# Attention slots of a gated cross-attention and mixture-of-experts block, laid out anew

## The chip, the cores and the metric

The kernel runs on one core of one Trainium2 chip. The metric is the device time of one execution in microseconds. Three runs of the kernel before took 846.04, 846.54 and 847.44 us; their median is 846.54. A further execution was taken with a profile: 843.13 us, with a span of 841.0 us from its first to its last instruction. All rows below are from that execution.

## The reference

A batch of 4 sequences of 1024 tokens (4096 tokens, 256 features) goes through a block of two halves, all in float32:

```python
x = x + tanh(g_xattn) * xattn(layernorm(x), ctx, mask)   # 8 heads of 64, 154 context rows per sequence
x = x + tanh(g_ffn)   * ffn(layernorm(x))
# xattn: q = x Wq; k, v = ctx Wk, ctx Wv; softmax(q k^T / 8, masked) v, then Wo and b_o
# ffn:   scores = sigmoid(x gate_w^T); sc = scores + e_bias
#        8 groups of 4 experts; a group counts the sum of its two best sc; the best 4 groups stay
#        the best 6 of their experts are taken; weights = scores / sum * 2.5
#        sum over the 6 of weight * relu(x up^T)^2 down^T   (inner width 128)
#        plus a shared expert of inner width 512 for every token
```

## The kernel before, in words

Five engines run their own instruction streams and meet at semaphores: TensorE (PE), VectorE (DVE), ScalarE (ACT), GpSimd (POOL) and the DMA queue of SyncE (SP). The order within each stream is written out by hand.

After a short stage that makes keys and values of the context, the tokens are worked in 32 tiles of 128. The attention loop runs over slots T = 0 to 34, and each engine has its own version of it. A slot works on several tiles at once: the scores of tile T, the transposed probabilities and head outputs of tile T-2, the output projection of tile T-3, the queries of tile T+1. Every four tiles make a block of the router: after norm_out (second layer norm, at T % 4 == 2) TensorE transposes the normed block and makes the logits (T % 4 == 3), VectorE finds groups and experts, TensorE ranks the chosen tokens per expert (`ranks`), VectorE turns the ranks into row numbers (`router_slots`) and weights. Where the text says r0, r1, r2, r3, it means slots with T % 4 of 0, 1, 2, 3.

TensorE's slot (L1250 to L1279) is: scores, probs_t part 0, in r1 ranks, in r3 normed_2_t, attn_out, probs_t parts 1 and 2, queries, in r3 logits, heads_out, in r3 logits_t, normed_1_t for tile T+2. The scores of a tile lie in three PSUM banks with 3, 2 and 3 heads. Two heads of bank 1 come from different halves of the rows, and the second of them waits for the first (`s_half`, L1116 and L1121).

ScalarE's slot (L546 to L567) saves PSUM results to SBUF and makes the exponentials, bank by bank, each bank after its maximum. The eight exponentials of a tile are 8 instructions on L497, each with a read of its sum. A bank can be written by the next slot's scores after its exponentials (`bank_free`, L1089).

VectorE's slot (L883 to L912) is: three maxima (one per bank), normalise of the tile before in the slots of DVE_NORM, statistics of later tiles (T < 6), residual of tile T-3 with its statistics, norm_in of tile T+2, router work by T % 4, and invert (reciprocal of the sums). The router work is: r1 router_slots; r2 norm_out, whose gaps between dependent instructions carry the weights of the block before; r3 router_groups; r0 router_select.

POOL's slot (L424 to L432) is: from T = 11 on six scatters, then normalise(T) unless VectorE does it (from T = 10 on, T % 4 of 2 and 3 are VectorE's), then in the first eight slots additions of a bias. A scatter (L418) is an indirect DMA that writes 128 token rows into the expert-sorted buffer in DRAM; six of them serve one tile, 192 serve all, and the first of a block waits for `s_slot`. After each a small memset (L412) follows. Scatters left over when the slots are done run on after the loop.

When all scatters have landed, the expert stage starts: SP loads 224 tiles of sorted rows, TensorE, ScalarE and VectorE compute the experts, and POOL scatters the results (L441), 224 of them, paced one by one. The shared expert's matmuls fill TensorE between the attention loop and the expert stage.

## Time and profile before

| | |
|---|---|
| median of three runs | 846.54 us |
| profiled execution | 843.13 us, span 841.0 us |
| PE, PEld busy | 733.2 us (87%), 626.1 us (74%) |
| POOL busy | 652.8 us (78%) |
| DVE busy | 530.0 us (63%) |
| ACT busy | 417.7 us (50%) |
| mean granted TensorE clock | 0.935 |
| POOL between 150 and 350 us | 172.6 of 200 us busy |
| PE between 150 and 350 us | 179.3 of 200 us busy |

PE is TensorE's matmuls, PEld its weight loads, which overlap them. Busy time is a union of the instructions' spans; L412 is line 412 of the kernel. A wait in square brackets behind a row is idle time of that engine just before the instruction, and the instruction that ended it; "issue" stands where no other engine was waited for.

### The profile page before, as it was taken

The numbers are of one execution on the slowest core, as the hardware profiler recorded it, in microseconds if no ns is written. First come the engines' busy times: TensorE is split into PE (matmuls) and PEld (weight loads), VectorE is DVE, ScalarE is ACT, GpSimd is POOL, SyncE is SP. The second block draws the span as 40 slices with busy tenths as digits, with TensorE's granted clock in tenths as the row PEclk, the third lists the DMA queues.
The fourth block names the chain that finished last, engine by engine and source line by source line (L and its number), as shares of the span: only waits on it lengthen the run. The fifth ranks groups of instructions, "written<-read, shape, count | busy, mean of one in ns | idle before, by whom it ended". The sixth has DMA issues, their size and how long they took to land.

```text
span 841.0 us, 17905 instructions
## 1 busy us (share of the span) xinstructions
PE 733.2 (87%) x5420; PEld 626.1 (74%) x5420; DVE 530.0 (63%) x1744; ACT 417.7 (50%) x1251; POOL 652.8 (78%) x903
## 2 busy tenths in 40 slices
PE   5979999989898989889898499998798989898777
PEld 4868888868787878766547488987687979777665
DVE  1765576868687776845722155665666858685673
ACT  1366656646455555425222377645465636556420
POOL 1264436798989898988888288888888888888884
PEclk9999999999898989899999699999888989898987
DMA  9900001422222222527283566667888979897754
GB/s 307 318 2 2 2 2 62 152 85 76 81 76 78 80 76 75 183 88 282 99 286 116 145 182 201 191 190 242 268 272 264 292 250 296 247 292 251 242 202 132
DMA packets 77663, 140.55 MB, mean 167 GB/s; under 512 B 13686, under 2 KB 60033, under 8 KB 77056
## 3 DMA queue, kind: packets, MB, share of 16 engines
q1 hardware_dynamic: 50896, 63.26, 24.7%
q0 software_dynamic: 19968, 52.34, 16.8%
q10 hardware_dynamic: 6704, 23.80, 9.0%
q8 instruction: 45, 0.74, 0.4%
q14 instruction: 50, 0.41, 0.2%
HBM read 73.80 MB, written 69.73 MB: 171 GB/s over the span
## 4 chain that ended last, share of the span: by engine, by line
POOL 44%; PE 25%; DVE 10%; issue 10%; DVEq 5%; DMA 3%; ACT 2%; ACTq 0%; SPq 0%; POOLq 0%
POOL token_parts L441 22%; POOL bias_o L412 12%; POOL routed_rows L418 10%; PE ps L1163 4%; PE ps L1152 4%; PE ps L1054 3%; PE ps L1139 2%; PE ps L1104 2%; PE ps L1075 2%; PE ps L1351 2%; PE ps L1066 1%; DVEq L731 1%; DVE nmax L707 1%; DVEq L722 1%; PE ps L1366 1%
## 5 line engine op out<-in xcount | busy, mean ns | idle before, releaser
L412 POOL MEMSET bias_o<- 128x320 bf16 x416 | 164.1, 394 | 0.1
L1351 PEld LDWEIGHTS ps<-att 128*128 128x128 f32 x896 | 127.6, 207 | 47.4 <-ACT att L581 36.0
L1351 PE MATMUL ps<-att 128*128 128x128 f32 x896 | 129.6, 292 | 33.3 <-ACT att L594 33.3
L418 POOL DMA_INDIRECT routed_rows<-x_n,slots x120 | 124.3, 1036 | 25.0 <-issue 19.7
L581 ACT ACTIVATE att<-ps 128x512 f32<-128x512 f32 x112 | 66.9, 597 | 150.2 <-PE ps L1339 92.4
L441 POOL DMA_INDIRECT token_parts<-hid,place x112 | 112.9, 1008 | 32.6 <-issue 17.9
L1366 PE MATMUL ps<-big,att 128*128 x448 | 121.3, 395 | 2.3 <-DVE att L980 2.2
L1366 PEld LDWEIGHTS ps<-big,att 128*128 128x128 f32 x448 | 79.8, 199 | 10.1 <-issue 3.4
L1339 PE MATMUL ps<-cst,mid 128*128 128x128 f32 x448 | 72.0, 286 | 13.6 <-DMA mid<-routed_rows 13.6
L594 ACT ACTIVATE att<-big 128x256 f32 x224 | 80.2, 409 | 0.6 <-issue 0.2
L497 ACT ACTIVATE att<-ps,nmax 128x154 f32<-128x154 f32 x176 | 65.8, 406 | 29.1 <-DVE nmax L707 29.1
L507 ACT ACTIVATE att<-ps 128x512 f32<-128x512 f32 (+1 forms) x96 | 48.1, 552 | 49.8 <-PE ps L1139 49.5
L1152 PE MATMUL ps<-att,big 128*64 128x128 f32 x1024 | 64.5, 276 | 7.0 <-DVE x_all L721 6.6
L1163 PE MATMUL ps<-hid,big 128*128 128x256 f32 x256 | 69.6, 421 | 0.0
L401 POOL TENSOR_TENSOR att<-att,rsum 128x1232 f32<-128x1232 f32 x14 | 31.4, 2245 | 49.1 <-DVE rsum L712 49.1
L1339 PEld LDWEIGHTS ps<-cst,mid 128*128 128x128 f32 x448 | 56.7, 150 | 14.4 <-issue 13.8
L1152 PEld LDWEIGHTS ps<-att,big 128*64 128x64 f32 x1024 | 56.3, 137 | 12.4 <-DVE x_all L721 8.2
L707 DVE TENSOR_REDUCE nmax<-ps 128x3 f32<-128x462 f32 (+1 forms) x96 | 49.3, 570 | 21.6 <-PE ps L1104 21.5
L1054 PE MATMUL ps<-x1t,hid 128*128 128x128 f32 x512 | 62.6, 275 | 0.0
L1054 PEld LDWEIGHTS ps<-x1t,hid 128*128 128x128 f32 x512 | 59.7, 192 | 0.3 <-issue 0.3
L1163 PEld LDWEIGHTS ps<-hid,big 128*128 128x128 f32 x256 | 51.6, 212 | 7.5 <-issue 0.5
L418 POOL DMA_INDIRECT routed_rows<-big,slots x48 | 51.0, 1062 | 7.9 <-issue 7.9
(239 smaller groups left out, 1474.2 us busy)
## 6 DMA issues: line engine op xcount, KB each, us to landing
mid<-routed_rows SPq DMA_DIRECT2D x224, 138.0 KB
big<-token_parts ACTq DMA_DIRECT2D x19, 768.0 KB, 5.6
x_n<-token_parts ACTq DMA_DIRECT2D x9, 768.0 KB
routed_rows<-pad_row SPq DMA_DIRECT2D x1, 4416.0 KB, 22.1
routed_rows<-pad_row SPq DMA_DIRECT2D x32, 138.0 KB, 3.1
big<-in_x SPq DMA_DIRECT2D x4, 1024.0 KB, 16.0
big<-in_w_moe SPq DMA_DIRECT2D x2, 2048.0 KB, 9.1
big<-in_w_moe SPq DMA_DIRECT2D x1, 4096.0 KB, 14.1
```

Of the source, the lines that this page charges most:

```text
L412: nc.gpsimd.memset(bias_o[:].bitcast(BF16)[:, 0:PAUSE], 0.0).then_inc(s_pause, 1)
L418: nc.gpsimd.indirect_dma_start(rows, bass.IndirectOffsetOnAxis(ap=slots[:, t, k:k + 1], axis=0), normed(t), None).then_inc(s_sca[t // TB % ...
L441: nc.gpsimd.indirect_dma_start(parts, bass.IndirectOffsetOnAxis(ap=place[:, p // 2 % 8, p % 2 * 2 + j:p % 2 * 2 + j + 1], axis=0), y_sb[p ...
L497: ins = A.activation(prob[T % 3][:, h * JP:h * JP + J], ps[:, q, i * J:(i + 1) * J], ACT.Exp, bias=nmax[:, T % 2, h:h + 1], accum_out=esum ...
L581: A.activation(xt[:, p % 2, :], ps[:, p % 2, :], ACT.Copy).then_inc(s_xts, 1)
L594: ins = A.activation(w_up[p % 2][:, j, :], w_exp[:, bass.ds(e, 1), 0:256].rearrange("p a n -> p (a n)"), ACT.Copy)
L1054: ins = M(ps[:, 6, m * P:(m + 1) * P], wq[:, c, m * P:(m + 1) * P], x1t[:, c, :], start=c == 0, stop=c == KC - 1, skip_group_check=True)
L1152: ins = M(ps[h % 2 * DH:(h % 2 + 1) * DH, 7, h // 2 * P:(h // 2 + 1) * P], v_all[b][:, at:at + DH], prob_t[:, c * P:(c + 1) * P], start=c ...
L1163: ins = M(ps[:, 7, 0:D], att_t[:, m * P:(m + 1) * P], wo[:, m, :], start=m == 0, stop=m == MC - 1, skip_group_check=True)
L1339: ins = nc.tensor.transpose(ps[:, p % 2, j * 256 + c * P:j * 256 + (c + 1) * P], ring[:, p % 6, j, c * P:(c + 1) * P], ident)
L1351: ins = M(ps[:, 2 + p % 2, j * P:(j + 1) * P], w_up[p % 2][:, j, c * P:(c + 1) * P], xt[:, p % 2, j * 256 + c * P:j * 256 + (c + 1) * P], ...
L1366: ins = M(ps[:, 6 + p % 2, j * D:(j + 1) * D], h_t[:, p % 2, j * P:(j + 1) * P], w_exp[:, bass.ds(e, 1), 256:512].rearrange("p a n -> p (a ...
```

## The change

The order of the slot changes on four engines. TensorE puts normed_1_t (now for tile T+1) straight behind the scores, writes bank 1 last, and holds back one head of the scores (`last_head`) until after attn_out and ranks; it waits there for the first maximum of the tile. The self-wait `s_half` goes. Semaphores are merged, so that a slot has six increments. ScalarE and VectorE take the banks in the order 0, 2, 1; the third maximum and its exponentials come later in the slot. VectorE starts r0 with router_groups and r1 with the selection of experts, both ahead of the maxima; the weights of a block are no longer made in the gaps of norm_out but in r1 behind invert, from expert numbers that the selection now leaves behind. POOL starts to scatter in slot 10 with five scatters in r0 and r1 and six in r2 and r3.

```diff
 POOL
-                if T >= 11:
-                    for i in range(sent, sent + TOPK):
+                if T >= FIRST_SCATTER:                      # FIRST_SCATTER = 10
+                    n = 5 if T % 4 < 2 else 6
+                    for i in range(sent, sent + n):
                         scatter(i)
-                    sent += TOPK
+                    sent += n
 ScalarE
-            def exps(T, q):
-                act.wait_ge(s_max, 3 * T + q + 1)
-                if q == 0 and T >= 3:
-                    act.wait_ge(s_ptp, 2 * T - 4)
+            def exps(T, i):
+                q = BANK_ORDER[i]                           # BANK_ORDER = (0, 2, 1)
+                act.wait_ge(s_max, 3 * T + i + 1)
+                if i == 0 and T >= 3:
+                    act.wait_ge(s_last, T)
...
                     exps(T, 1)
-                    exps(T, 2)
                 if 2 <= T < NT + 2:
                     save_prob_t(T - 2, 1)
                     save_prob_t(T - 2, 2)
+                if T < NT:
+                    exps(T, 2)
                 if T + 1 < NT:
                     save_q(T + 1)
 VectorE
-            def maxima(T, q):
-                if q == 0:
-                    dve.wait_ge(s_sc, T + 1)
+            def maxima(T, i):
+                q = BANK_ORDER[i]
+                if i == 0:
+                    dve.wait_ge(s_sc, T + 2)
+                if i == 2:
+                    dve.wait_ge(s_last, T + 1)
...
# router_select is cut in two; at the end of router_select_experts:
+                V.scalar_tensor_tensor(number, iota_e.unsqueeze(1).broadcast_to([P, TB, NE]), 1.0, sel[:], ALU.add, ALU.mult)
+                dve.drain()
+                for i in range(TB):
+                    V.max(numbers[:, i, :], number[:, i, :])
+                dve.drain()
# the two products hot and picked move from router_slots to the head of router_weights,
# and norm_out loses all instructions of the weights (L734 to L758)
             for T in range(NT + 3):
+                r, b = T % 4, (T - 8) // 4
+                if r == 0 and T >= 8:
+                    router_groups(b)
+                if r == 1 and T >= 9:
+                    router_select_experts(b)
                 if T < NT:
-                    for q in range(3):
-                        maxima(T, q)
-                if T - 1 in DVE_NORM:
-                    dve.drain()
-                    normalise(T - 1)
+                    maxima(T, 0)
+                    maxima(T, 1)
                 if T < 6:
                     stats(8 + 4 * T)
...
                 if T >= 3:
                     residual(T - 3)
+                if T < NT:
+                    maxima(T, 2)
                 if T + 2 < NT:
                     norm_in(T + 2)
-                if T % 4 == 1 and T >= 9:
-                    router_slots((T - 9) // 4)
+                if T - 1 in DVE_NORM:
+                    normalise(T - 1)
+                if r == 0 and T >= 8:
+                    router_select_groups(b)
+                if r == 1 and T >= 9:
+                    router_slots(b)
+                if T < NT:
+                    invert(T)
+                if r == 1 and T >= 9:
+                    router_weights(b)
                 if T == NT + 2:
                     V.memset(x_n2c[:, :, R_BASE:ROW], 0.0)
-                if T % 4 == 2 and T >= 6:
+                if r == 2 and T >= 6:
                     norm_out((T - 6) // 4)
-                if T % 4 == 3 and T >= 7:
-                    router_groups((T - 7) // 4)
-                if T % 4 == 0 and T >= 8:
-                    router_select((T - 8) // 4)
-                if T < NT:
-                    invert(T)
 TensorE
             def scores(T):
                 b = T // (NT // NB)
+                bank_free(T, 0)
+                mask_row(b, 0)
+                bank_free(T, 1)
+                mask_row(b, 2)
                 pe.wait_ge(s_q, T + 1)
-                bank_free(T, 1)
+                for m in range(3):
+                    head(b, m, 0)
+                    head(b, m + 1, 1)
+                bank_free(T, 2)
                 mask_row(b, 1)
-                bank_free(T, 2)
-                mask_row(b, 0)
-                mask_row(b, 2)
-                head(b, 0, 0)
-                head(b, 0, 1).then_inc(s_half, 1)
...
-                pe.wait_ge(s_half, T + 1)
-                head(b, 3, 0).then_inc(s_sc, 1)
+                ins = head(b, 0, 1)
+                if T + 1 == NT:
+                    ins.then_inc(s_sc, 1)
+
+            def last_head(T):
+                pe.wait_ge(s_max, 3 * T + 1)
+                ins = head(T // (NT // NB), 3, 0)
+                if T < 2:
+                    ins.then_inc(s_last, 1)
...
                 if T < NT:
                     scores(T)
+                    if T + 1 < NT:
+                        normed_1_t(T + 1)
...
                     probs_t(T - 2, 0)
-                if T % 4 == 1 and T >= 9:
-                    ranks((T - 9) // 4)
...
                 if T >= 3:
                     attn_out(T - 3)
+                if T % 4 == 1 and T >= 9:
+                    ranks((T - 9) // 4)
+                if T < NT:
+                    last_head(T)
...
-                if T + 2 < NT:
-                    normed_1_t(T + 2)
```

## Rows read from the trace of the kernel before

**Rows 1.** The page's chain that ended last: share of the span by engine.

```profile
POOL 44%; PE 25%; DVE 10%; issue 10%; DVEq 5%; DMA 3%; ACT 2%; ACTq 0%; SPq 0%; POOLq 0%
```

**Rows 2.** Source line L418, the scatters: durations min/median/max in ns, first and last start.

```profile
L418 POOL DMA_INDIRECT routed_rows<-x_n,slots x120: 966/966/1937, 132.7 to 430.9; - x120
...
L418 POOL DMA_INDIRECT routed_rows<-att,slots x24: 966/966/968, 432.4 to 467.2; - x24
```

**Rows 3.** Chain of waits in order of time, at normalise(28): start us, us, what.

```profile
332.73 2.24 POOL att L401
```

**Rows 4.** Timeline of PE, first matmuls of slots 0, 10, 12, 18, 19, 20, 28.

```profile
37.55 0.48 PE L1095 MATMUL ps<-mask_bf,ones_bf 64*128 64x308 bf16 x3 [0.61 <-issue]
...
124.03 0.50 PE L1095 MATMUL ps<-mask_bf,ones_bf 64*128 64x308 bf16 x3
...
144.30 0.49 PE L1095 MATMUL ps<-mask_bf,ones_bf 64*128 64x308 bf16 x3
...
206.33 0.50 PE L1095 MATMUL ps<-mask_bf,ones_bf 64*128 64x308 bf16 x3
...
214.83 0.50 PE L1095 MATMUL ps<-mask_bf,ones_bf 64*128 64x308 bf16 x3
...
231.47 0.50 PE L1095 MATMUL ps<-mask_bf,ones_bf 64*128 64x308 bf16 x3
...
320.28 0.50 PE L1095 MATMUL ps<-mask_bf,ones_bf 64*128 64x308 bf16 x3
```

**Rows 5.** Timeline of PE inside slots 5, 18 and 19.

```profile
84.99 1.97 PE L1152 MATMUL ps<-att,big 128*64 128x128 f32 x32 [2.47 <-DVE x_all L721]
...
208.29 1.89 PE L1163 MATMUL ps<-hid,big 128*128 128x256 f32 x8
...
220.14 2.19 PE L1176 MATMUL ps<-cst,x_n 128*128 128x128 f32 x8 [3.18 <-DVE x_n L772]
222.12 3.62 PE L1163 MATMUL ps<-hid,big 128*128 128x256 f32 x8
```

**Rows 6.** Timeline of DVE after the loop: router of block 7, first and last instructions.

```profile
402.43 0.29 DVE L789 TENSOR_SCALAR score<-ps 128x128 f32<-128x128 f32 x1 [1.84 <-PE ps L1191]
...
407.94 0.48 DVE L825 MAX8 best<-masked 128x8 f32<-128x34 f32 x4
...
409.49 0.29 DVE L832 TENSOR_TENSOR sel<-masked_r,masked 128x128 bf16<-128x128 f32 x1
411.23 0.29 DVE L836 TENSOR_TENSOR key<-ps,cst 128x128 f32<-128x128 f32 x1 [1.45 <-PE ps L1201]
...
413.42 0.95 DVE L859 TENSOR_TENSOR hot<-key,best 128x768 f32<-128x768 f32 x1
...
418.27 0.18 DVE L880 TENSOR_TENSOR att<-weight,total 128x24 f32<-128x24 f32 x1
```

**Rows 7.** Timeline of DVE in slot 16: maxima, normalise, residual, norm_in.

```profile
190.58 1.52 DVE L707 TENSOR_REDUCE nmax<-ps 128x3 f32<-128x462 f32 x3
...
192.19 1.44 DVE L716 TENSOR_TENSOR att<-att,rsum 128x1232 f32<-128x1232 f32 x1
...
193.55 0.42 DVE L721 TENSOR_TENSOR x_all<-ps,x_all 128x256 f32<-128x256 f32 x1
...
194.66 0.38 DVE L679 TENSOR_SCALAR x_n<-big,mv,rstd 128x256 f32<-128x256 f32 x1
```

**Rows 8.** Timeline of DVE in slot 6: norm_out of block 0, without router work.

```profile
92.74 0.17 DVE L732 TENSOR_SCALAR nwt<-mv 128x4 f32<-128x4 f32 x1
...
95.69 1.38 DVE L772 TENSOR_SCALAR x_n<-x_all,mv,rstd 128x256 f32<-128x256 f32 x4
```

**Rows 9.** Timeline: norm_in beside L401, and a scatter beside VectorE's L716.

```profile
211.34 2.64 DVE L679 TENSOR_SCALAR x_n<-big,mv,rstd 128x256 f32<-128x256 f32 x1
...
223.14 1.94 POOL L418 DMA_INDIRECT routed_rows<-big,slots  x1 [0.17 <-issue]
```

**Rows 10.** Chain of waits in slot 1: the eight exponentials of a tile.

```profile
46.12 3.07 ACT att L497 x16
```

More of the change, by code:

```diff
@@ L33 @@
 BANK_0 = (0, 3, 5)
+BANK_ORDER = (0, 2, 1)
 HALVES = ((0, 4), (1, 5), (2, 6), (3, 7))
@@ L55 @@
 GAP = 5
+FIRST_SCATTER = 10
 DVE_NORM = tuple(t for t in range(10, NT) if t % 4 in (2, 3))
@@ L501, in save_prob_t @@
             def save_prob_t(T, g):
-                if g <= 1:
-                    act.wait_ge(s_ptp, 2 * T + g + 1)
-                if g == 0 and T >= 1:
-                    act.wait_ge(s_hx, T + 4)
+                if g == 0:
+                    act.wait_ge(s_ptp, T + 1)
+                    if T >= 1:
+                        act.wait_ge(s_hp, T)
+                elif g == 1:
+                    act.wait_ge(s_last, T + 3)
                 n = 256 if g == 2 else 512
@@ L733, in norm_out @@
                 V.tensor_scalar(half, mv[:, :, 1], EPS, -0.5, ALU.add, ALU.mult)
-                if b >= 1:
-                    V.tensor_reduce(w, picked[:], op=ALU.add, axis=AX_X)
-                    V.tensor_scalar(r[:, :, R_TO:R_TO + TOPK], cst[:, C_DST:C_DST + TB * TOPK].rearrange("p (t k) -> p t k", t=TB),
-                                    float(TB * (b - 1) * P * TOPK), None, ALU.add)
                 dve.drain()
                 V.tensor_scalar(tmp.bitcast(I32), a.bitcast(I32), 1, None, ALU.logical_shift_right)
-                if b >= 1:
-                    V.tensor_reduce(total[:], w, op=ALU.add, axis=AX_X)
                 dve.drain()
                 V.tensor_scalar(y.bitcast(I32), tmp.bitcast(I32), -1.0, RSQRT_MAGIC, ALU.mult, ALU.add)
-                if b >= 1:
-                    V.tensor_scalar(total[:], total[:], 1e-20, None, ALU.add)
                 dve.drain()
-                V.tensor_tensor(a, y, y, ALU.mult)
-                if b >= 1:
-                    V.reciprocal(total[:], total[:])
-                dve.drain()
-                V.tensor_tensor(a, a, half, ALU.mult)
-                if b >= 1:
-                    V.tensor_scalar(total[:], total[:], tanh_g[:, 1:2], ROUTED_SCALE, ALU.mult, ALU.mult)
-                dve.drain()
-                V.scalar_tensor_tensor(y, a, 1.5, y, ALU.add, ALU.mult)
-                if b >= 1:
-                    V.tensor_tensor(r[:, :, R_W:R_W + TOPK], w, total[:].unsqueeze(2).broadcast_to([P, TB, TOPK]),
-                                    ALU.mult).then_inc(s_slot, 1)
-                dve.drain()
-                for _ in range(2):
+                for _ in range(3):
                     V.tensor_tensor(a, y, y, ALU.mult)
@@ L783, in add_late @@
                                        ALU.mult, ALU.add).then_inc(s_acc2, 1)
+            number, numbers = masked_r[:, :, 0:NE], group_r[:, :, 0:8]
             first, other, low, chosen = [grp[:, i, :, :] for i in range(4)]
@@ L858, in router_slots @@
                     V.tensor_copy(run[:, seg * NE:(seg + 1) * NE], live)
-                V.tensor_tensor(hot[:], key[:].unsqueeze(2).broadcast_to([P, TB, TOPK, NE]),
-                                best[:, :, 0:TOPK].unsqueeze(3).broadcast_to([P, TB, TOPK, NE]), ALU.is_equal)
-                dve.drain()
-                V.tensor_tensor(picked[:], hot[:], score[:].unsqueeze(2).broadcast_to([P, TB, TOPK, NE]), ALU.mult)
                 dve.drain()
@@ L867, in router_weights @@
                 w = weight[:]
+                V.tensor_tensor(hot[:], number.unsqueeze(2).broadcast_to([P, TB, TOPK, NE]),
+                                numbers[:, :, 0:TOPK].unsqueeze(3).broadcast_to([P, TB, TOPK, NE]), ALU.is_equal)
+                dve.drain()
+                V.tensor_tensor(picked[:], hot[:], score[:].unsqueeze(2).broadcast_to([P, TB, TOPK, NE]), ALU.mult)
+                dve.drain()
                 V.tensor_reduce(w, picked[:], op=ALU.add, axis=AX_X)
@@ L915, in _ @@
             router_groups(7)
-            router_select(7)
+            router_select_groups(7)
+            router_select_experts(7)
             router_slots(7)
@@ L1083, in _ @@
                     queries(0)
-            normed_1_t(1)
             pe.wait_ge(s_ma, saved(0, len(groups) - 1))
```

41 lines of the change are left out of this document (18 added, 23 removed).

## The prediction

> **What bounds the kernel now.** I read the chain of waits first, then the source lines of the two POOL instructions that stand in it, then TensorE's timeline slot by slot, and last VectorE's timeline inside a slot. The chain's shares show POOL ahead of all [rows 1]. Its work has two parts: 192 row scatters (L418) and, in the last stage, 224 result scatters (L441). The source line of L418 shows the first part: first issue at 132.7 us, last at 467.2, and in the last 24 one every (467.2 - 432.4) / 23 = 1.51 us [rows 2]. The expert stage waits for all of them, so I call 467.2 the end E; what follows E is untouched by the change and I let it move along as a block.
>
> E is set from one place in the attention stage. POOL runs its slots in order: some scatters, then normalise(T). In slots with T % 4 of 0 and 1 (r0 and r1; r2 and r3 are normalised by VectorE) it must wait for VectorE's invert(T). From normalise(28), which starts at 332.73 [rows 3], nothing holds it any more: two normalises, 6 + 78 scatters, E 134.5 us later. So the question is when normalise(28) can start, and how many scatters are then left.
>
> The slots themselves: TensorE's first mask matmul marks each slot's start [rows 4]. Slots 0 to 9 take 124.03 - 37.55 = 86.5 us; slots 12 to 27 take 175.98, that is 44.0 per four. An r2 slot takes 8.50 and an r3 slot 16.64. The r2 slot is TensorE's own pace: attn_out starts 1.96 after the slot and runs 1.89, and the rest follows without a named wait. In the r3 slot TensorE waits 3.18 for norm_out, and then runs at its lower clock level: L1176, which follows, and L1163 with 3.62 where it took 1.89 [rows 5]. A wait of 2.47 in slot 5 had no such sequel: L1152 took its 1.97 at once [rows 5].
>
> **The change, part by part.** (1) TensorE's order. normed_1_t moves ahead in its slot; the wait on its own half-written bank goes, and one head's scores move behind attn_out, where they wait for VectorE's first maximum. The removed self-wait and semaphore are worth between 0 and some 0.3 us of the 8.50; I take 0.15, an unstalled slot of 8.35. The new wait is the dear part: behind it in TensorE's queue stand both remaining transposes of the probabilities, the queries and heads_out. Unstalled, TensorE reaches it 3.9 after the slot's start (1.96 + 0.37 for normed_1_t + 1.73 of attn_out's issue - 0.15 for the head taken out), and from there to the next slot it needs 4.6 (8.50 - 1.96 - 1.89, less the moved normed_1_t, plus the head). So if VectorE's first maximum of a slot is late, the slot takes that moment + 4.6. The third maximum now waits for the last transpose of the slot (5.1 unstalled); VectorE reaches it at 5.7, after the residual, so that wait costs nothing as long as the residual stands ahead of it. SP's queue is not touched.
>
> (2) VectorE's order. Prices: router groups and group selection 5.51 (402.43 to 407.94; the groups alone about 3.2), expert selection 1.84 (to 409.49 + 0.29), slots 2.19 (411.23 to 413.42), hot, picked and weights 5.03 (to 418.27 + 0.18) [rows 6]. New are the expert numbers, one product of L832's shape (0.29), four MAX8 as in L825 (0.48) and two drains: 0.9. A slot's own work is three maxima 1.52, residual and norm_in 1.49 (193.55 to 195.04), normalise 1.36 to the next start [rows 7], invert 0.1. norm_out without router work takes 2.95 to its first output and 1.38 to 2 for the four [rows 8]; the weights that filled its gaps before (2 us of a 7 us stretch) now stand alone.
>
> Now r0 holds groups, maxima, residual, normalise and group selection: 0.2 + 5.51 + 1.52 + 1.49 + 1.36 + 0.1 = 10.2 us in a slot that TensorE does in 8.65 (first maximum at 3.4 to 4.0, just in time). r1 starts 1.6 late and puts expert selection first: 1.84 + 0.9 + 1.52 + 1.49 + 2.19 + 0.1 + 5.03 = 13.1. r2 has 1.52 + 1.49 + 0.1 + 4.6 = 7.7, r3 4.5. The sum, 35.5 us, would fit under four slots of TensorE, but it is heaped in r0 and r1, and each maximum stands behind the heap.
>
> (3) The meeting with POOL. Beside POOL's normalise a norm_in took 2.64 instead of 0.38, and beside VectorE's normalise a scatter took 1.94 instead of 0.97 [rows 9]. So L401 shuts out VectorE's tensor_scalar, and an instruction of VectorE with two SBUF inputs shuts out POOL. What an instruction with two SBUF inputs suffers behind L401 no row shows: between 0 and L401's 2.24 [rows 3]. I take the wait in full, as the 1.94 is the nearest row. The Trainium skill (SBUF - State Buffer, "Who interferes with whom") says the same of two-input VectorE instructions against a GpSimd instruction that reads SBUF, the later one waiting out the whole; no row here has that order, and without it the sum below would be about 4 us smaller.
>
> In steady state POOL waits for invert(r0), so its normalise(r0) starts 1.7 after r1's start and ends at 4.0, over the expert selection: L832, due 1.55 into it, is 0.8 late. First maximum at 5.15 to 5.8, TensorE's late head at 5.9, **slot r1 = 5.9 + 4.6 = 10.5**. VectorE goes on to invert at 10.45 and hot; POOL's five scatters (7.6, and 0.7 for the one that meets hot) end at 12.5, and its normalise(r1) then runs to 14.75, over the first tensor_scalar of the weights, due at 13.3. The weights end at 16.2, which is 5.7 into r2; first maximum done at 6.35, **slot r2 = 6.4 + 4.6 = 11.0**. Its eight exponentials (3.07 [rows 10]) and the copies between them end at 10.4, only then invert and norm_out: first two outputs at 14.4, 3.4 into r3. TensorE is there at 2.15, so a wait remains. **Slot r3**: 16.64 - 3.18 - 1.1 - 1.7 for the clock in those two rows, less 0.3 for what else ran at it, = 10.3, and new waits of 1.3 and 0.3 for norm_out's outputs and 0.3 for ScalarE's copy: 12.2. **Slot r0**: 8.65. Four slots: 42.35 against 44.0.
>
> (4) Before the steady state. In slots 0 to 5 the statistics of later tiles stand ahead of the third maximum, and its exponentials now stand ahead of the copy of the queries: by my estimate +0.4, +0.4, +0.8 in slots 0 to 2 (bounds 0 and the 2 to 5 us that the statistics take, of which the shorter queue of exponentials gives most back), nothing where TensorE covers it. Slot 7 waits for norm_out (+0.9), slot 9 is an r1 slot (10.5 for 8.8), slot 8 gains 0.4, the covered ones 0.1 each, and normed_1_t(1) leaves the start (-0.4): slot 10 starts at 126.8, 2.8 later than now. In slot 9 POOL has no scatters yet, so normalise(9) falls between hot and picked in full: weights end 6.4 into slot 10, at 133.2. The scatters "from slot 10 on" so start no earlier than today's 132.7. Slot 10 takes 11.7, slot 11 12.2: slot 12 starts at 150.7, 6.4 behind. Slot 28 starts at 150.7 + 4 x 42.35 = 320.1, 0.2 ahead.
>
> (5) POOL. Normalise(28) waits for invert(28), 10.3 into the slot: 330.4, 2.3 earlier than now. But five scatters instead of six per r0 and r1 slot leave more undone: 5 + 82 stand behind it instead of 6 + 78, 3 x 1.51 = 4.5. E moves by -2.3 + 4.5 = +2.2. POOL itself would need 22 x 1.51 + 2 x 2.24 + 2 x 0.97 for the long scatters beside VectorE's normalises = 39.6 per four slots, so it waits in each r0 and the fewer scatters per slot save it nothing. TensorE's shared-expert tail ends before E and moves with the slots. Sum against the profiled execution: 843.13 (span 841.0 and 2.1 around it) + 2.2 = 845.3; the median of the three runs is 3.4 above that execution, so **848.7 us**.
>
> **The rivals.** (a) Faster: VectorE's heap is shorter. The place is slots r1 and r2; if POOL's normalises don't catch the expert selection and the weights, r1 is 9.8 and r2 10.1, four slots 40.75, slot 12 at 148.4; E moves by (148.4 + 163.0 + 10.3) - 332.73 + 4.5 = -6.5: 840.0. It wins from four slots under 41.8. Its far end is POOL without a wait: 192 x 1.51 + 10 x 2.24 + some 10 for long scatters after 133, E at 455 to 458; I let the range go 10 under today. For it: four-element tensor_scalars are short targets; against: VectorE is loaded without a gap from r0's start to the middle of r2, so POOL's 2.24 always meets something. (b) No change: one of the two meetings costs and the other not, four slots about 41.8, and the remaining gain is paid back by the three scatters: 846.5. For it: POOL's queue is nearly full either way. (c) The clock: if the late head's wait in r2 passes the 2.47 that did no harm towards the 3.18 that did, the slot's rest runs at the lower level, 3 us more, of which r3 gives back 1.5 as norm_out is then in time: 1.5 x 5 later, 856. For it: slot 10 has 3.2 by my count; against: steady r2 has 2.5.
>
> **How the numbers follow.** My forecast has 0.38, (a) 0.36, (b) 0.18, (c) 0.08. About 0.2%, 1.7 us, is what a measurement of this kernel tells from no change. Faster 0.36, same 0.18, slower 0.46. The range reaches from (a)'s far end to (c): 836.5 to 857. The forecast's own, with four slots of 42.25 to 43.1, is 848.3 to 852.
>
> **What would show it.** TensorE's longest named wait moves from L1176 to the late head's matmul in r1 and r2, put down to VectorE's maxima, 2 to 2.5 us each; the half-speed L1163 of r3 is gone; POOL's idle before L401 grows to over 2 us in r0; the first L418 is at about 133. I am wrong if r1 and r2 take under 10 us, if the first scatter is at 125 or earlier, or if L401 has no idle before it while E comes earlier.

## The result, and the profile after

The changed kernel takes 865.07 us (median of 8 runs, 863.49 to 866.11), the kernel before 846.99 in the same comparison: 1.0204 times as long, 95% interval 1.0181 to 1.0226. The prediction had the sign and missed the size, 848.7 with a range to 857.0. The profiled execution takes 862.93 us, span 861.1.

First the chain of waits of the changed kernel, share of the span by engine, against [rows 1]:

```profile
POOL 49%; DVE 16%; PE 15%; issue 9%; DVEq 4%; ACT 3%; DMA 3%; ACTq 0%; SPq 0%; POOLq 0%
```

VectorE's share went from 10% to 16%, TensorE's from 25% to 15%. The scatters (now L420) against [rows 2]:

```profile
L420 POOL DMA_INDIRECT routed_rows<-x_n,slots x120: 966/966/1722, 139.5 to 448.0; - x120
...
L420 POOL DMA_INDIRECT routed_rows<-att,slots x24: 966/966/970, 449.6 to 484.3; - x24
```

The end E moved from 467.2 to 484.3, by 17.1 of the 20.1 us by which the spans differ. The rest lies behind the last scatter: 861.1 - 484.3 = 376.8 against 841.0 - 467.2 = 373.8. In the twelve kernels below that stretch is 376.3 to 378.9, and 377.7 in experiment 4, which has the order of before; so it is the profiled execution of before that is short there (its 843.13 lies 3.9 below the median), and nothing of the change. E is what has to be explained.

TensorE's timeline, first matmuls of slots 10, 12 and 28, against [rows 4]:

```profile
133.61 0.37 PE L1099 MATMUL ps<-mask_bf,ones_bf 64*128 64x462 bf16 x2
...
159.44 0.37 PE L1099 MATMUL ps<-mask_bf,ones_bf 64*128 64x462 bf16 x2
...
336.92 0.37 PE L1099 MATMUL ps<-mask_bf,ones_bf 64*128 64x462 bf16 x2
```

Slot 10 starts 9.6 later than before, slot 12 15.1, slot 28 16.6. So nearly all of the loss is made in slots 0 to 11, where the prediction had 6.4, and the sixteen slots behind them take 177.5 us against 176.0, where it had 169.4. Behind the start of slot 28 the changed kernel is 2.31 sooner at normalise(28) (10.14 into the slot, before 12.45 [rows 3, 4]) and needs 2.77 more from there to E: +16.64 - 2.31 + 2.77 = +17.1. POOL's row of normalise(28):

```profile
347.06 2.24 POOL L403 TENSOR_TENSOR att<-att,rsum 128x1232 f32<-128x1232 f32 x1 [5.14 <-DVE rsum L722]
```

**Slots 2, 3 and 7.** Timeline of the changed kernel, TensorE, VectorE, ScalarE and POOL, rows in order of time:

```profile
58.31 0.48 DVE L717 TENSOR_REDUCE nmax<-ps 128x2 f32<-128x308 f32 x1
...
58.82 0.39 ACT L501 ACTIVATE big<-ps,nmax 128x154 f32<-128x154 f32 x1 [2.73 <-DVE nmax L717]
...
60.21 1.44 PE L1108 MATMUL ps<-big 64*128 64x154 f32 x12 [2.13 <-ACT big L474]
...
63.69 2.12 PE L1171 MATMUL ps<-hid,big 128*128 128x256 f32 x8
...
98.11 2.24 POOL L403 TENSOR_TENSOR att<-att,rsum 128x1232 f32<-128x1232 f32 x1 [3.14 <-DVE rsum L722]
98.12 2.25 DVE L741 TENSOR_SCALAR nwt<-mv 128x4 f32<-128x4 f32 x1
...
100.31 2.09 POOL L394 TENSOR_TENSOR x_all<-big,bias_o 128x256 f32<-128x256 f32 x3
...
100.52 0.54 DVE L744 TENSOR_SCALAR nwt<-nwt 128x4 int32<-128x4 int32 x1
101.13 0.60 DVE L746 TENSOR_SCALAR rstd<-nwt 128x4 int32<-128x4 int32 x1
...
105.18 1.97 PE L1184 MATMUL ps<-cst,x_n 128*128 128x128 f32 x8 [3.08 <-DVE x_n L760]
106.94 2.68 PE L1171 MATMUL ps<-hid,big 128*128 128x256 f32 x8
```

At 60.21 TensorE has stood 2.13 us for ScalarE's copy of the queries (L474). That copy comes behind the exponentials of the third maximum of slot 2, for which ScalarE waited 2.73. VectorE had the statistics of later tiles and the chain of their inverse roots ahead of that maximum, from 53.17 to 58.23. Slot 3 takes 12.98 us (before 8.49), as its first matmuls behind the wait also run in part at the lower of the two clock levels: the granted clock is 0.87 over the slot, where 1.00 is the upper level and 0.50 the lower. In slot 7 the inversion, now ahead of norm_out, releases POOL's normalise at the very moment at which norm_out begins: its first instruction, 0.17 elsewhere, takes 2.25, the next ones that meet POOL's additions take 0.54, 0.60 and 0.60, and TensorE stands 3.08 us and then has a granted clock of 0.50 in L1184. Slot 7 takes 15.57 (before 10.45).

**The steady slots.** Busy time by stretch, slots 16 to 19; columns: stretch, its length, busy time of PE, PEld, DVE, ACT, POOL (number of instructions), granted clock, busy share of the DMA engines, GB/s:

```profile
203.72:212.68 8.96, 8.96 (x90) 7.82 (x90) 7.92 (x32) 5.75 (x22) 4.51 (x8) 1.00 0.18 65
212.68:222.90 10.22, 9.23 (x96) 8.17 (x95) 8.85 (x43) 5.89 (x22) 8.22 (x10) 1.00 0.16 58
222.90:236.52 13.62, 10.61 (x89) 9.29 (x89) 10.67 (x27) 6.01 (x22) 12.46 (x16) 0.87 0.20 73
236.52:248.00 11.48, 11.06 (x114) 9.16 (x113) 7.35 (x17) 7.40 (x26) 10.31 (x15) 1.00 0.26 88
```

And the timeline of three engines in r0, r1 and r2 (slots 16 to 18), against [rows 5, 6]:

```profile
207.73 0.53 PE L1108 MATMUL ps<-big 64*128 64x154 f32 x2
...
217.94 0.53 PE L1108 MATMUL ps<-big 64*128 64x154 f32 x2 [0.99 <-DVE nmax L717]
...
223.47 3.28 DVE L864 TENSOR_TENSOR picked<-hot,score 128x768 f32<-128x768 f32 x1
...
223.67 2.25 POOL L403 TENSOR_TENSOR big<-big,rsum 128x1232 f32<-128x1232 f32 x1
...
229.20 0.18 DVE L878 TENSOR_TENSOR big<-weight,total 128x24 f32<-128x24 f32 x1
...
229.99 0.53 PE L1108 MATMUL ps<-big 64*128 64x154 f32 x2 [3.02 <-DVE nmax L717]
...
231.16 3.38 PE L1059 MATMUL ps<-x1t,hid 128*128 128x128 f32 x16
```

picked takes 3.28 where it takes 0.96 alone: it ends at 226.75, 0.83 behind the end of POOL's L403 (225.92). The weights end at 229.38, 6.5 into r2, the late head waits 3.02 for the first maximum behind them, and the queries that follow (1.95 at the full level) take 3.38; the slot's granted clock is 0.87, and 0.54 from 231.16 to 234.47. In r3 the half-speed rows of [rows 5] are gone, as forecast: the lower level has moved from r3 to r2, not away.

### The profile page after: what moved, and what is told of

Same layout as the page of the kernel before. It is cut to its first block, busy times and chain, and to the rows that moved or that the text cites. A ratio compares the mean times of both kernels' runs of the same rounds, so it can differ in the third digit from the quotient of the medians.

```text
span 861.1 us, 17968 instructions
## 1 busy us (share of the span) xinstructions
PE 743.7 (86%) x5420; PEld 631.8 (73%) x5420; DVE 549.7 (64%) x1784; ACT 422.6 (49%) x1251; POOL 651.1 (76%) x903
## 4 chain that ended last, share of the span: by engine, by line
POOL 49%; DVE 16%; PE 15%; issue 9%; DVEq 4%; ACT 3%; DMA 3%; ACTq 0%; SPq 0%; POOLq 0%
POOL token_parts L444 25%; POOL bias_o L414 13%; POOL routed_rows L420 10%; PE ps L1171 2%; PE ps L1059 2%; PE ps L1161 2%; DVE picked L864 2%; PE ps L1108 2%; DVE nmax L717 2%; PE ps L1080 2%; ACT att L501 1%; PE ps L1148 1%; PE ps L1071 1%; ACT big L501 1%; DMA token_parts<-x_n,place 1%
## 5 line engine op out<-in xcount | busy, mean ns | idle before, releaser
L420 POOL DMA_INDIRECT routed_rows<-x_n,slots x120 | 121.7, 1014 | 23.2 <-issue 19.7
L1108 PE MATMUL ps<-big 64*128 64x154 f32 x512 | 60.8, 301 | 29.5 <-DVE nmax L717 24.2
L403 POOL TENSOR_TENSOR att<-att,rsum 128x1232 f32<-128x1232 f32 x14 | 32.1, 2290 | 63.5 <-DVE rsum L722 63.5
L1108 PEld LDWEIGHTS ps<-big 64*128 64x128 f32 x512 | 48.9, 188 | 41.5 <-DVE nmax L717 30.0
L1059 PE MATMUL ps<-x1t,hid 128*128 128x128 f32 x512 | 70.3, 297 | 0.0
L1349 PEld LDWEIGHTS ps<-cst,mid 128*128 128x128 f32 x448 | 56.9, 150 | 15.2 <-issue 14.9
L1059 PEld LDWEIGHTS ps<-x1t,hid 128*128 128x128 f32 x512 | 66.9, 211 | 0.3 <-issue 0.3
L717 DVE TENSOR_REDUCE nmax<-ps 128x3 f32<-128x462 f32 (+1 forms) x96 | 52.4, 573 | 20.2 <-PE ps L1052 18.3
L1171 PE MATMUL ps<-hid,big 128*128 128x256 f32 x256 | 62.7, 389 | 0.0
L983 DVE TENSOR_SCALAR x_n<-ps 128x256 f32<-128x256 f32 x56 | 23.8, 425 | 54.0 <-PE ps L1361 51.6
```

The source lines that it names most:

```text
L420: nc.gpsimd.indirect_dma_start(rows, bass.IndirectOffsetOnAxis(ap=slots[:, t, k:k + 1], axis=0), normed(t), None).then_inc(s_sca[t // TB % ...
L1059: ins = M(ps[:, 6, m * P:(m + 1) * P], wq[:, c, m * P:(m + 1) * P], x1t[:, c, :], start=c == 0, stop=c == KC - 1, skip_group_check=True)
L1108: return M(ps[:, q, at:at + J], q_t[r, m, :], k_all[r, m, b * J:(b + 1) * J], start=False, stop=True, skip_group_check=True)
L1171: ins = M(ps[:, 7, 0:D], att_t[:, m * P:(m + 1) * P], wo[:, m, :], start=m == 0, stop=m == MC - 1, skip_group_check=True)
L1349: ins = nc.tensor.transpose(ps[:, p % 2, j * 256 + c * P:j * 256 + (c + 1) * P], ring[:, p % 6, j, c * P:(c + 1) * P], ident)
```

## The experiments

Experiments 1 to 4, 5 to 8 and 9 to 12 each have runs of the kernel before beside them (medians 846.83, 846.82 and 848.03 us); ratios are to these. Slot lengths and E are read from the TensorE and POOL timelines as above, of one profiled execution each, and that one can lie some us off the median of its kernel; where it matters, the text says so.

**1. The late head's wait.**

```diff
-                pe.wait_ge(s_max, 3 * T + 1)
+                pe.wait_ge(s_half, T + 1)        # set by head(b, 0, 1); last tile left out
```

> The changed kernel, with the late head waiting for TensorE's own write of bank 1 (as the kernel before did) and not for VectorE's first maximum. Theory 'place of the wait': TensorE stands 3.0 us at the late head in every second slot of a block because the router's weights keep VectorE, and the clock then falls for 3.41 us (13.63 us slot). With the late head free, the transposes behind it run inside that wait, the stall is under 1.5 us, the clock doesn't fall: four slots 44.3 to 41 to 42, over five blocks 10 to 16 us less, 849 to 855. Rival 'VectorE sets it': the same 3 us stand at the next slot's first wait, four slots 43.8 to 44.5, total 863 to 866.

Measured: 867.38 us, 1.0245 (1.0222 to 1.0268). TensorE's waits in slots 16 to 19, and the busy time of the four:

```profile
234.49 1.09 PE L1160 MATMUL ps<-att,big 128*64 128x128 f32 x14 [1.53 <-DVE x_all L732]
...
242.47 0.65 PE L1183 MATMUL ps<-cst,x_n 128*128 128x128 f32 x4 [2.23 <-DVE x_n L761]
```
```profile
207.34:251.64 44.30, 39.22 (x379) 33.32 (x379) 34.81 (x116) 24.77 (x92) 34.49 (x45) 1.00 0.19 69
```

The place of the wait is refuted; the total is even 1.4 above the rival's range. r2 fell to 12.05 and r3 rose to 13.93; the waits now stand at the residual and at norm_out's outputs. The four slots take 44.30 at a granted clock of 1.00, against 44.28 at 0.96 with the wait at the late head: here neither the late head nor the clock sets the time. The two longest waits that are left are for VectorE. Unstalled slots stay at 8.96; but bank 1 is written some 2.5 us before TensorE comes to this wait, so the run does not show what the self-wait of before had cost at its old place.

**2. The inversion behind norm_out.**

```diff
-                if T < NT:
+                if r != 2 and T < NT:
                     invert(T)
...
                 if r == 2 and T >= 6:
                     norm_out((T - 6) // 4)
+                if r == 2 and T < NT:
+                    invert(T)
```

> The changed kernel, with the inversion of the third slot of a block put behind norm_out again, as before the change. Theory 'POOL collides with the first norm_out': slot 7 has 15.57 us because the inversion of slot 6 released POOL's normalise 98.11 to 100.35 and an add 100.31 to 102.40 upon norm_out's first instructions (2.25 and three of 0.54 to 0.60 where 0.1 to 0.2 are usual), so that TensorE waits 3.08 and then runs 3.4 us at the lower clock. With the order back slot 7 has 10 to 11.5 us, the total falls by 4 to 5.5: 859.5 to 861. Later blocks stay at 44.3, as nothing of POOL waits for their inversion there. Rival 'norm_out is late by itself' (its statistics come late): slot 7 stays at 15 to 15.6, total 864 to 866.

Measured: 854.23 us, 1.0079 (1.0057 to 1.0101): 10.8 less than the changed kernel. VectorE's timeline at norm_out of block 0:

```profile
98.01 0.17 DVE L741 TENSOR_SCALAR nwt<-mv 128x4 f32<-128x4 f32 x1
...
98.32 0.17 DVE L744 TENSOR_SCALAR nwt<-nwt 128x4 int32<-128x4 int32 x1
```

No instruction is stretched, and slot 7 takes 10.67 instead of 15.57: the collision is shown. Counted from the start of slot 6 norm_out begins 1.0 us sooner as well (6.8 instead of 7.8), since it no longer stands behind the inversion's own wait for ScalarE. The gain is twice what I expected, because I was wrong on the later blocks: slot 11 went from 14.70 to 10.67, the steady r3 from 11.43 to 11.48 down to 10.66 to 10.67. There it is not POOL's normalise but the wait of the inversion itself that norm_out no longer stands behind. In slot 18 of the changed kernel:

```profile
233.83 0.20 DVE L722 RECIPROCAL rsum<-esum 128x8 f32<-128x8 f32 x1 [1.56 <-ACT att L501]
```

Four slots (mean of slots 12 to 27) took 43.25 against 44.37.

The r2 slots of this kernel hold a natural test of the clock: five times the late head waits as long, and the queries behind it, rows in pairs:

```profile
179.41 0.53 PE L1110 MATMUL ps<-big 64*128 64x154 f32 x2 [3.02 <-DVE nmax L717]
180.58 3.54 PE L1061 MATMUL ps<-x1t,hid 128*128 128x128 f32 x16
...
222.92 0.53 PE L1110 MATMUL ps<-big 64*128 64x154 f32 x2 [3.01 <-DVE nmax L717]
224.09 1.95 PE L1061 MATMUL ps<-x1t,hid 128*128 128x128 f32 x16
```

Three times the level fell (queries 3.54, 3.11, 3.30, granted clock of the slot 0.87 to 0.88) and the slot took 13.6 to 13.7 us, twice it did not (1.95, granted clock 1.00) and the slot took 12.04. So the fall costs 1.6 us a time here, and the length of one wait does not decide whether it comes.

**3. The weights back in norm_out's pauses** (sum, inverse and product; hot and picked stay behind the inversion of r1).

```diff
 norm_out(b), between its own steps, for b >= 1:
+                    V.tensor_reduce(w, picked[:], op=ALU.add, axis=AX_X)
...
+                    V.tensor_tensor(r[:, :, R_W:R_W + TOPK], w, total[:]..., ALU.mult).then_inc(s_slot, 1)
                 if r == 1 and T >= 9:
-                    router_weights(b)
+                    router_pick()                # hot and picked alone
```

> The changed kernel, with the sum, its inverse and the weights (eight small instructions) back in the pauses of norm_out; only hot and picked stay behind the inversion in the second slot. Theory 'the tail of the weights makes the late head wait': VectorE ends that tail some 2.5 us sooner, the wait of the late head in the third slot goes from 3.0 to under 1, no lower clock there, slot 13.6 to 10 to 11; norm_out gets 0.5 to 1.5 longer and the fourth slot's wait 0.4 to 1 to 2: four slots 41.5 to 43, total 852 to 860. Rival 'it only moves': the fourth slot loses what the third gains (its stall over 2 us, the lower clock there), four slots 43.8 to 44.8, total 863 to 867.

Measured: 861.71 us, 1.0164 (1.0145 to 1.0183), between the two forecasts; four slots 44.48 in the profiled execution, which at 867.35 is the longest of the four. TensorE's waits in slots 26 and 27:

```profile
318.50 0.53 PE L1133 MATMUL ps<-big 64*128 64x154 f32 x2 [0.55 <-DVE nmax L717]
...
328.30 0.66 PE L1209 MATMUL ps<-cst,big 128*128 128x128 f32 x4 [2.51 <-DVE big L782]
```

The late head's wait went to 0.55 and r2 to 9.58, as the theory had it; r3 rose from 11.48 to 15.68. In these slots the rival is right: by itself the step only moves the wait. What the 3.4 us of the median come from is not shown.

**4. The kernel before with the new scatter schedule alone.**

```diff
-                if T >= 11:
-                    for i in range(sent, sent + TOPK):
+                if T >= FIRST_SCATTER:
+                    n = 5 if T % 4 < 2 else 6
+                    for i in range(sent, sent + n):
```

> The kernel before, with only the scatters' schedule changed: five or six a slot from slot 10 on in the place of six from slot 11 on. Theory 'the tail is POOL's queue': three scatters more stand behind the last normalise, each 0.9 to 1.5: plus 2.7 to 4.5, 849.5 to 851.5. Rival 'hidden': five in the first two slots shorten POOL's queue where it matters and take off as much, 846 to 848.

Measured: 844.0 us, 0.9966 (0.994 to 0.9993). Neither expectation: a small gain. VectorE's norm_in in slot 22 and TensorE's wait in slot 23:

```profile
254.59 1.26 DVE L681 TENSOR_SCALAR x_n<-big,mv,rstd 128x256 f32<-128x256 f32 x1
```
```profile
262.01 2.20 PE L1178 MATMUL ps<-cst,x_n 128*128 128x128 f32 x8 [1.81 <-DVE x_n L774]
```

With one scatter fewer ahead of it POOL's normalise of r1 starts 1.5 us sooner against TensorE's slots. The norm_in that met it for 2.64 in slot 18 [rows 9] and 2.77 in slot 22 now takes 1.26 there, norm_out is sooner, r3's wait 1.81 instead of the 3.18 of slot 19 [rows 5], and r3 takes 13.4 to 14.2 from slot 19 on instead of 16.6 to 16.7. Slot 28 starts 7.5 sooner. Of that the three scatters more behind normalise(28) take back 4.7 (139.2 us from there to E against 134.5), and E is 2.9 sooner. So the tail cost what I had put on it, 4.5; what I had denied is the gain ahead of it.

**5. The statistics behind the third maximum.**

```diff
-                if T < 6:
-                    stats(8 + 4 * T)
-                    stats(10 + 4 * T)
...                                        # norm_in_scale too
                 if T + 2 < NT:
                     norm_in(T + 2)
+                if T < 6:
+                    stats(8 + 4 * T)
+                    stats(10 + 4 * T)
...
```

> The changed kernel, with the statistics of x (slots 0 to 5) and their inverse roots behind the third maximum and norm_in, not before them. Theory 'the early slots wait for the third maximum': slot 3 has 12.98 us because TensorE stood 2.13 us for queries that hang on the late maximum of slot 2 and then ran 3.41 us at the lower clock; now slot 3 has 8.5 to 9.5, total 4 less: 860 to 862. Rival 'VectorE has too much in these slots wherever it stands': slots 0 to 5 together change by less than 1, total 864 to 866.

Measured: 856.89 us, 1.0109 (1.0076 to 1.0143): 8.2 less than the changed kernel. Slot 3 took 8.96 instead of 12.98, slots 5 and 6 8.96 each instead of 10.64 and 9.47, slot 2 8.65 instead of 9.27; slot 10 started 6.6 sooner, E was 6.1 sooner. The cause is shown, and it was larger than slot 3 alone.

**6. Both moves.** Edits 2 and 5 together.

> The changed kernel, with the inversion behind norm_out (854.2 by itself) and the statistics behind the third maximum. Theory 'the two losses are apart': slot 3 8.5 to 9.5, slot 7 10.7, the rest of the slots as with the inversion alone (10.7 in the fourth slot of a block, 12 to 13.7 in the third): 849.5 to 851. Rival 'a sooner head is given back at POOL's queue': 853 to 855.

Measured: 845.68 us, 0.9999 (0.9973 to 1.0025), below the theory's range, as experiment 5 gave twice what that had counted. The two gains add up: 865.07 - 10.8 - 8.2 = 846.1. These two places on VectorE, neither of them a move of router work, weigh as much as the whole net difference to the kernel before. It is a balance: the scatter schedule's gain (experiment 4) and the late weights in r2 (experiments 7 and 8) are still in it.

**7. And picked ahead of the inversion.**

```diff
                 if r == 1 and T >= 9:
                     router_slots(b)
+                    router_pick()                # hot and picked
                 if r != 2 and T < NT:
                     invert(T)
```

> As the one before it (inversion behind norm_out, statistics behind the third maximum), and hot and picked ahead of the inversion in the second slot of a block, so that POOL's normalise, which the inversion releases, starts behind picked. Theory 'picked waits out POOL's normalise': picked 3.28 to 0.95, the tail of the weights ends 2 us sooner, the wait of the late head in the third slot 3.0 to 1, no lower clock there, slot 13.6 to 10.5 to 11.5: five times 2.2 to 3, total 836 to 841. Rival 'another one waits': the last product of the weights waits out the same normalise, or the normalise comes 1.9 us later and TensorE waits for it; third slot 12 to 13.7, total 847 to 851.

Measured: 839.18 us, 0.9905 (0.9875 to 0.9936). VectorE's work of slot 17, and POOL beside it:

```profile
205.55 0.96 DVE L862 TENSOR_TENSOR picked<-hot,score 128x768 f32<-128x768 f32 x1
...
206.88 2.24 POOL L403 TENSOR_TENSOR big<-big,rsum 128x1232 f32<-128x1232 f32 x1 [1.04 <-DVE rsum L722]
...
207.52 1.63 DVE L869 TENSOR_SCALAR big<-cst 128x24 f32<-128x24 f32 x1
...
209.28 1.02 POOL L420 DMA_INDIRECT routed_rows<-x_n,slots  x1 [0.16 <-issue]
...
209.48 0.79 DVE L874 TENSOR_SCALAR total<-total 128x4 f32<-128x4 f32 x1
```

picked takes 0.96, but the next tensor_scalars now meet POOL (1.63 for 0.36, until L403 ends at 209.12; 0.79 for 0.17, until the scatter behind it ends at 210.30), so 1.9 of the 2.3 us that picked saves are lost in this slot, much as the rival had it. r2 came to 12.0 on average (11.1 to 12.7) against 13.0 in experiment 6, and two of the r3 slots gave 0.8 back; slots 12 to 27 together took 4.1 us less, which is E's gain. The profiled execution (842.82) lies 3.6 above the median, so the gain of 6.5 in the medians is more than these slots show. The total is in the theory's range; the slot is nearer to the rival's.

**8. Edits 2, 3 and 5 together.**

> Inversion behind norm_out, statistics behind the third maximum, and the sum, inverse and product of the weights in the pauses of norm_out; hot and picked stay behind the inversion of the second slot. With weights in the pauses alone the third slot had 9.6 and the fourth 15.7, the lower clock having moved there. Theory 'the inversion ahead of norm_out was the other half of that wait': x_n 1 to 1.5 sooner, the fourth slot 12 to 13, four slots 40.5 to 42, total 838 to 845. Rival 'norm_out with the weights is too long in any order': fourth slot 15 to 15.7, four slots 44, total 847 to 851.

Measured: 838.56 us, 0.9902 (0.9871 to 0.9932). Slots 20 to 23:

```profile
228.06:269.61 41.55, 38.38 (x380) 32.93 (x380) 34.32 (x116) 24.94 (x92) 37.73 (x49) 1.00 0.22 80
```

With the inversion out of norm_out's way r3 takes 12.3 to 12.6 from slot 19 on, and the granted clock of these four slots is 1.00. The weights' move, worth nothing in the steady slots by itself, is worth 7 us here.

**9. TensorE's new order with VectorE's old one.**

```diff
-                    maxima(T, 0)
-                    maxima(T, 1)
+                    for i in range(3):
+                        maxima(T, i)
+                if T - 1 in DVE_NORM:
+                    normalise(T - 1)
...                                        # and the router's parts, weights and invert where they were before
```

> The changed kernel's TensorE order, semaphores and scatters with the VectorE order of the kernel before: three maxima in a row, router work at the places of before, sums and weights in the pauses of norm_out, inversion last in each slot. Theory 'VectorE's new order is the whole loss, TensorE's order is good by itself': 840 to 848. Rival 'the two orders belong together': the third maximum now hangs on the late head, which comes behind the first maximum and attn_out, some 5 us into a slot; VectorE stands there with its own work behind it, 2 to 3 us in the slots with router work; four slots 46 to 52, total 855 to 885.

Measured: 863.83 us, 1.0197 (1.0165 to 1.023). VectorE's longest wait between 200 and 330 us (us in total, times, longest):

```profile
DVE nmax L717 <- PE ps L1170: 22.5, 12, 4.3
```

VectorE stands for the third maximum, which waits for the last transposes of the slot (L1170), and these stand behind the late head: the rival's mechanism, and its total. Its price per four slots was too high, 44.35 and not 46 to 52; that the wait falls in part into time that VectorE has to spare is my reading, not shown. TensorE's and ScalarE's new order costs some 20 us against experiment 4 as long as VectorE's order does not fit it (the new expert numbers, 0.9 us a block in the changed kernel, are in that).

**10. All four moves** (2, 3, 5 and 7; the weights in the pauses, picked ahead of the inversion).

> All four moves: inversion behind norm_out, statistics behind the third maximum, weights in the pauses of norm_out, hot and picked ahead of the inversion of the second slot. Theory 'POOL is what is left': the scatters end at 458.9 in the kernel without the last move, with POOL idle for no more than 1.3 us ahead of a normalise; TensorE's slots get shorter (third slot 9.5 to 9.0) but the last scatter moves by less than 1.5: 836 to 839. Rival 'VectorE still sets it': the scatters end 3 to 5 us sooner, 833 to 836.

Measured: 837.74 us (835.12 to 839.44), 0.9883 (0.9844 to 0.9922), the lowest median of all, though its interval overlaps those of experiments 7 and 8. POOL's scatters, and POOL's waits from the first to the last of them (us in total, times, longest):

```profile
L420 POOL DMA_INDIRECT routed_rows<-att,slots x24: 966/967/970, 423.2 to 458.0; - x24
```
```profile
...
POOL routed_rows L420 <- DVE x_n L767: 6.5, 2, 5.6
POOL big L403 <- DVE rsum L722: 2.5, 2, 1.5
POOL att L403 <- DVE rsum L722: 2.1, 2, 1.0
```

E is 458.0 against 458.9 in experiment 8, although slot 31 starts 1.8 sooner. From the first scatter on POOL waits 4.6 us for inversions (L722), where the changed kernel had 24.5. "POOL is what is left" holds, and E stands where the prediction had put POOL without a wait, 455 to 458.

**11. Experiment 8 with the late head on the self-wait** (edit 1).

> Inversion behind norm_out, statistics behind the third maximum, weights in the pauses (838.6 without more), and the late head waiting for TensorE's own write, as before the change, not for VectorE's first maximum. Theory 'which wait the late head has matters little now': the wait behind it moves 0 to 1.6 us within the slot, total 836 to 841. Rival 'the first maximum's wait was worth something by itself' (the self-wait holds TensorE's queue until the write of bank 1 is through, some 0.2 to 0.3 us in each of 32 slots): 843 to 848.

Measured: 840.98 us, 0.9911 (0.9875 to 0.9946), against 838.56 with the first maximum's wait; the intervals overlap. By the medians the choice of wait matters little. In the profiled execution (842.75, the longest of its four) r3 takes 13.4 to 15.0 from slot 19 on, and E is 462.9 against 458.9; so a small loss is not excluded.

**12. Experiment 10 with six scatters in each slot** (`n = TOPK`).

> All four moves and six scatters in each slot from slot 10 on, in the place of five or six. Theory 'POOL is full from the first scatter on': the order of its work changes and not its sum, the last scatter within 1.5 us of the kernel with five or six, 835 to 839. Rival 'the schedule still sets it' (three scatters fewer behind the last normalise): 831 to 834. Third: normalise comes 1.5 us later in two slots of a block, TensorE waits for it: 839 to 845.

Measured: 839.16 us, 0.9895 (0.986 to 0.9929), E 462.6. The time lies at the border of the first theory and the third and cannot tell them apart; the slots speak against the first: r3 took 16.0 to 16.6 against 12.2 to 12.3 from slot 19 on, and slots 12 to 27 together 11.5 us more. But the third has only a small part of it right, as TensorE waits no more than 0.8 us a time for a normalise. One more scatter puts POOL's normalise of r1 upon norm_out, as in slot 7 of the changed kernel. VectorE and POOL in slot 22, where that tensor_scalar takes 0.44 in experiment 10:

```profile
259.74 3.30 DVE L753 TENSOR_SCALAR rstd<-nwt 128x4 int32<-128x4 int32 x1
...
260.76 2.25 POOL L403 TENSOR_TENSOR att<-att,rsum 128x1232 f32<-128x1232 f32 x1
```

E is only 4.6 later, as fewer scatters are left by then.

## Why the prediction missed

**The steps that failed.** The miss in E is 14.9 us (17.1 measured, 2.2 predicted). Slot 12 was 8.7 later than forecast, slots 12 to 27 took 8.1 more, and the stretch from normalise(28) to E took 1.8 less than my 139.0.

- "Before the steady state", part (4), is the first. I had priced the late third maximum in slots 0 to 2 at 0.4, 0.4 and 0.8, "nothing where TensorE covers it". TensorE did not cover it: in slot 3 the wait is 2.13, and that slot is 4.5 longer than before; experiment 5 gives all of it back but the 0.5 of every unstalled slot. Slot 7 I had at +0.9 for norm_out's own length. I had read that POOL's L401 shuts out a tensor_scalar [rows 9], and that the inversion releases it, but applied the two only to r0 and r1; the place where the change puts the inversion right ahead of norm_out was not on my list (experiment 2). Slot 11, an r3 slot, took 14.70 where I had 12.2; experiment 2 takes it to 10.67. Slot 9, at 9.16, was better than my 10.5.
- Part (3), slot r2, is the second: 13.63 measured, 11.0 predicted. The weights end 6.5 into the slot, predicted 5.7, and the late head waits 3.0 where I had 2.5. POOL's normalise(r1) came 11.0 into r1, not 12.5, and so met picked (2.3 us lost) and not the first tensor_scalar of the weights (1.45 by my count). Of the 2.6 that the slot is longer, 0.7 is the later head, 0.35 the way from there to the next slot, 4.95 where the clock stays up (222.92 to 227.87 in experiment 2) against my 4.6, and 1.6 the lower level. That level is rival (c), to which I had given 0.08; its condition, a wait between the 2.47 and the 3.18 of [rows 5], is no threshold, as experiments 2 and 4 show. The other slots came to 8.96 (8.65), 10.22 (10.5) and 11.48 (12.2).
- Part (1), the unstalled slot: 8.96, not 8.35, where the old one is 8.50. The 0.15 that I took for the self-wait and the semaphore is shown by no run: experiment 1 does not test it. Holding one head back costs the 0.46 by which the slot is longer (rows below).
- Part (5): "the fewer scatters per slot save it nothing" is wrong for the kernel before (experiment 4), and with the four moves too (experiment 12 against 10: 11.5 us in slots 12 to 27). I looked at POOL's sum of work and not at what its normalise meets.
- Two of the sums do not come out as they are printed. From the late head on, 8.50 - 1.96 - 1.89, less 0.37 and with 0.15 for the head, is 4.4 and not 4.6. The weights, with hot at 10.45, 5.03 of work and 1.45 of waiting, end at 16.9 and not at 16.2; that is 6.4 into r2, close to the measured 6.5.

Part (1) in rows. Before, the masks and all eight heads of slot 18 take 1.47, from 206.33 [rows 4] to

```profile
207.80 0.66 PE L1139 MATMUL ps<-cst,att 128*128 128x128 f32 x4
```

In slot 16 of the changed kernel, which starts at 203.72, the masks and seven heads take the same 1.47, and the late head (207.73) 0.46 more:

```profile
205.19 0.44 PE L1052 MATMUL ps<-cst,x_n 128*128 128x128 f32 x2
...
208.19 0.87 PE L1148 MATMUL ps<-cst,big 128*128 128x128 f32 x6
```

That 0.46 is the whole difference of 8.96 to 8.50, read from the rows; no run takes it apart.

That the sign came right is luck in part. The forecast loss was the scatters behind normalise(28), +4.5, with a gain in the slots; measured, the loss is in the slots, and the scatter schedule by itself gains 2.8 (experiment 4).

**What held.** E as the end that counts, and that the first scatter starts no sooner (139.5 against 132.7, POOL waiting for the weights; predicted about 133). Normalise(28) comes 10.1 into its slot, predicted 10.3. The full price of a two-input instruction behind L401: predicted 2.24, measured 3.28 - 0.96 = 2.32. By the Trainium skill (SBUF - State Buffer, "Who interferes with whom") a VectorE instruction with two SBUF inputs contends with a GpSimd instruction that reads SBUF, by an exclusive lock, so that the later one is blocked. picked beside L403 agrees in length: in slots 9, 13 and 25, where its row starts 0.16 to 0.82 behind L403's, and in slots 17, 21 and 29, where it starts 0.20 ahead of it, it ends 0.8 behind L403; which of the two was issued first in the latter the rows do not show. Most of the signs of the last part came: the late head's wait on VectorE's maxima in r2 (in r1 it is 0.99, not 2 to 2.5), the r3 rows at full speed, POOL's idle of 5.1 ahead of L403 in r0. None of the signs by which I would have been wrong came: all three looked for a kernel faster than forecast.

**The rivals.** (a) and (b) needed four slots of 41.8 or less; in the changed kernel these came only with VectorE's order mended (41.59 in experiment 10). (c) named the mechanism of r2 but not its weight: 1.6 us a time in experiment 2, while in experiment 1 the four slots take as long without the fall. The loss against the kernel before was in two places that none of the rivals had.

## What to carry to other kernels

When an instruction that releases another engine is moved, ask what the released engine will collide with at its new place; here one reciprocal ahead of norm_out instead of behind it cost 10.8 us, by POOL's normalise that it released and by its own wait for ScalarE. When a wait is handed from an engine's own queue to another engine (the third maximum behind the late head), everything ahead of it on that other engine becomes part of the slot, the start-up work of the first slots too, so price the first slots one by one and not by the steady pattern. A lengthening that looks like the clock's may be another engine's chain: the same four slots took 44.3 us with the clock at 1.00.

## What the runs showed of the hardware

- The granted clock does not follow from the length of one wait. The same 3.01 to 3.02 us before the same matmul were followed by the lower level three times and by the full one twice (experiment 2), and L1178 at 262.01 ran 2.20, where 1.04 is usual, after a wait of only 1.81 (experiment 4).
- POOL's plain additions (L394) hold up small instructions of VectorE too: 0.54, 0.60 and 0.60 where 0.17 is usual. Three additions of 0.7 each run from 100.31 to 102.40, and the delayed instructions end at 101.06, 101.73 and 102.41, about where an addition ends.
- Two fp32 matmuls of one head by themselves take 0.46 us of TensorE's time, and 12 of them in a row, alternating between the two halves of the rows, 0.78.
